# A perceiver layer with top-k cross-attention on eight cores: a reciprocal and two scaled copies moved ahead, seven fewer wide dummy matmuls, ACT's copies reordered, and two diagonal terms moved ahead of attention

**Trace summary.** One profiled execution on the slowest core, in us unless ns is written; L12 is line 12 of the kernel. 1 busy time (PEld: TensorE's weight loads), 2 busy tenths in 40 slices (PEclk: granted clock), 3 DMA queues, 4 the chain that ended last, 5 costly groups with the idle time before them and its releaser, 6 DMA issues.

```text
span 66.8 us, 1335 instructions; the slowest of 8 cores (64.0 to 66.8 us)
## 1 busy us (share of the span) xinstructions
PE 61.5 (92%) x470; PEld 42.8 (64%) x470; DVE 39.1 (59%) x136; ACT 32.1 (48%) x97; POOL 21.9 (33%) x41
## 2 busy tenths in 40 slices
PE   5989999999997999999799999999999999997830
PEld 5879756757855999455569777773243735793510
DVE  4345459999985790032948642565699907735220
ACT  3549762998439971222745460224455173452200
POOL 1009556999985022003550252003000030116110
PEclk9999999999999999999999999999998888888755
DMA  0768899999999999999700000000000000000000
GB/s 0 207 111 189 241 334 299 292 358 335 304 373 373 324 353 324 314 343 382 304 20 0 0 0 0 0 10 0 0 0 0 0 0 0 0 0 10 0 0 20
DMA packets 2124, 9.72 MB, mean 145 GB/s; under 512 B 387, under 2 KB 1028, under 8 KB 1606
## 3 DMA queue, kind: packets, MB, share of 16 engines
q1 hardware_dynamic: 1974, 9.50, 44.2%
q10 hardware_dynamic: 144, 0.14, 0.6%
HBM read 9.60 MB, written 0.03 MB: 144 GB/s over the span
## 4 chain that ended last, share of the span: by engine, by line
PE 81%; DMA 4%; ACT 4%; DVE 3%; POOL 2%; issue 1%; DVEq 0%; POOLq 0%
PE ps_y L715 10%; PE ps_y L705 7%; PE ps_score L934 6%; DMA query<-in_query 4%; PE ps_y L953 3%; PE ps_film L705 3%; PE ps_film L934 3%; PE ps L934 3%; PE ps L799 3%; PE ps_score L754 3%; PE ps L705 3%; PE ps_att L944 2%; PE ps_q L944 2%; PE ps_score L809 2%; PE ps_w L953 2%; PE ps_q L817 2%
## 5 line engine op out<-in xcount | busy, mean ns | idle before, releaser
L715 PE MATMUL ps_y<-const-bfloat16-1.0 128*128 128x512 bf16 (+1 forms) x41 | 11.7, 341 | 0.0
L705 PE MATMUL ps_y<-const-bfloat16-1.0 128*128 128x128 bf16 x79 | 8.7, 283 | 1.1 <-PEq L1313 0.8
L705 PEld LDWEIGHTS ps_y<-const-bfloat16-1.0 128*128 128x128 bf16 x79 | 7.5, 135 | 2.0 <-issue 1.0
L1004 ACT ACT_TABLE_LOAD x5 | 6.4, 1283 | 1.2 <-PEq L1313 1.1
L1161 POOL TENSOR_TENSOR rsz<-msz,halfneg 128x1 f32<-128x1 f32 x4 | 2.3, 568 | 12.9 <-ACT junk L1128 12.9
L715 PEld LDWEIGHTS ps_y<-const-bfloat16-1.0 128*128 128x128 bf16 x41 | 5.2, 132 | 1.8 <-issue 0.9
L934 PE MATMUL ps_score<-wg,hT 128*64 128x512 f32 x16 | 4.6, 660 | 0.1
L630 DVE SCALAR_TENSOR_TENSOR sg<-th,ps_score 128x512 f32<-128x512 f32 x4 | 2.7, 685 | 3.0 <-ACT th L1118 3.0
L1118 ACT ACTIVATE th<-ps_score,rhalf 128x512 f32<-128x512 f32 x4 | 2.7, 687 | 2.8 <-PE ps_score L934 1.9
L490 DVE MATCH_REPLACE8 R<-top,R 128x512 f32<-128x512 f32 x6 | 4.0, 676 | 0.0
L486 DVE MAX8 top<-R 128x8 f32<-128x512 f32 x6 | 3.9, 680 | 0.0
(11 more groups left out here) (301 smaller groups left out, 145.8 us busy)
## 6 DMA issues: line engine op xcount, KB each, us to landing
wg<-in_wg SPq DMA_DIRECT2D x1, 2048.0 KB, 14.6
wu<-in_wu SPq DMA_DIRECT2D x1, 2048.0 KB, 21.2
wd<-in_wd SPq DMA_DIRECT2D x1, 2048.0 KB, 25.6
wpack<-in_wpack SPq DMA_DIRECT2D x1, 1076.0 KB, 8.8
rows<-in_rows SPq DMA_DIRECT2D x1, 580.0 KB, 9.4
ctxT<-in_ctxT SPq DMA_DIRECT2D x2, 192.0 KB, 4.5
ctxG<-in_ctxG SPq DMA_DIRECT2D x1, 384.0 KB, 8.8
w<-in_w SPq DMA_DIRECT2D x1, 256.0 KB, 5.3
```

Source lines behind the costliest of these rows:

```text
L705: mm(idle[:, 0:P], unit, unit, start=True, stop=True)
L715: mm(ps_y[:, 0:width], unit, many[:, 0:width], start=True, stop=True)
L1004: a(nothing[:, n:n + 1], ones[:, 0:1], func)
```

**Timings so far.**

- median of 3 runs: 68.47 us (67.91 to 68.52)
- the profiled execution's own time: 68.9 us
- its span, slowest of 8 cores: 66.8 us (64.0 to 66.8)
- PE busy: 61.5 us, 92%
- DVE / ACT / POOL busy: 39.1 / 32.1 / 21.9 us
- chain that ended last, by engine: PE 81%, DMA 4%, ACT 4%, DVE 3%, POOL 2%
- wide dummies (L715): 41 matmuls, 10% of the chain
- granted TensorE clock, share of full, 0 to 45 us: 1.00
- the same, 45 to 60 us, and from 60 us: 0.87, 0.65

**Computes.**

```python
# block 1: 4 heads of 32, top 32 of 512 context rows, mean over heads
scores = einsum('bthd,bghd->bhtg', Q, K) / sqrt(32)
topv, topi = top_k(scores, 32)
attn = zeros_like(scores).at[..., topi].set(softmax(topv))
c_t = einsum('btg,bgd->btd', attn.mean(axis=1), V)
x = layernorm(x_text, g_norm_in, b_norm_in)
scale_in, shift_in = split(c_t @ W_film_in + b_film_in, 2)
x = x * (1.0 + mod_gate * scale_in) + mod_gate * shift_in
# s4d: the taps depend on weights alone
A = A_re + 1j * A_im;  C = C_re + 1j * C_im;  dtA = exp(log_dt)[:, None] * A
dC = C * (exp(dtA) - 1.0) / A
K = 2.0 * einsum('dn,dnl->dl', dC, exp(dtA[:, :, None] * arange(L))).real
y = irfft(rfft(x) * rfft(K)) + x * D_skip
y = y * (1.0 + mod_gate * scale_out) + mod_gate * shift_out
xt = x_text + y
# then layernorm, gelu MLP, layernorm; block 2: quantized attention; block 3: 8 experts, top 2
```

**Change tried.** The reciprocal of |A|^2 goes ahead of the first MAX8, and POOL computes its input first. ACT makes `Gb` after the low angles instead of after the high ones. PE issues fewer wide dummies: seven fewer ahead of the spectrum matmul, net. On ACT, the copy of PT goes ahead of the first exponentials, the denominators and the first selector go ahead of other copies, and the copies of attnT stand around that of wvf. The terms `negS0` and `D_skip` are issued ahead of attention, as matmuls with 32 columns of weights of which 31 are zero, into another part of the bank.

```diff
-        half = sb("half", [1, 1])
+        half = sb("half", [1, T])
-        negS0 = sb("negS0", [P, 1])
+        negS0 = sb("negS0", [P, T])
...
 # DVE
+            dve.wait_ge(s["s4_sum"], 1)
+            v.reciprocal(inv[:], squared_A[:]).then_inc(s["s4_inv"], 1)
...
             largest(0, 0, scores(0))
-            dve.wait_ge(s["s4_sum"], 1)
-            v.reciprocal(inv[:], squared_A[:]).then_inc(s["s4_inv"], 1)
             strike(0, 0, ps_score[0][:, :])
...
 # PE
             keep_busy(2)
-            searched(1, 2, 2)
+            searched(1, 2)
...
-            searched(4, 5)
+            searched(4, 4)
...
-            searched(6, 6, 2)
-            searched(7, 7)
+            searched(5, 5)
             pe.wait_ge(s["s4_P"], 1)
...
-            searched(8, 9)
+            searched(7, 7)
             pe.wait_ge(s["s4_P"], 2)
...
             last.then_inc(s["s4_PT"], 1)
-            keep_busy(1)
+            searched(8, 9)
...
-            searched(11, 11)
             for i in range(2):
                 pe.wait_ge(s["s4_Z"], 2 + i)
...
                 last.then_inc(s["s4_ZT"], 1)
-                keep_busy(2)
+                keep_busy(1)
+            searched(12, 13)
             pe.wait_ge(s["s4_PT_sb"], 1)
             pe.wait_ge(s["s4_ZT_sb"], 2)
...
             last.then_inc(s["s4_sums"], 1)
+            pe.wait_ge(s["s4_Gb"], 1)
+            pe.wait_ge(s["in_row0"], 16)
+            mm(ps_KT[0:T, 3 * D:], negS0[:], ident, start=True, stop=False)
+            mm(ps_KT[0:T, 3 * D:], half[:], first_row("D_skip"), start=False, stop=False)
...
             pe.wait_ge(s["s4_own"], 1)
             for b in range(BASE):
-                mm(ps_KT[b * T:(b + 1) * T, 0:D], own_stride, taps_own[:, b]..., start=True, stop=(b > 0))
-            pe.wait_ge(s["s4_Gb"], 1)
-            pe.wait_ge(s["in_row0"], 16)
-            mm(ps_KT[0:1, 0:D], negS0[:], ident, start=False, stop=False)
-            mm(ps_KT[0:1, 0:D], half[:], first_row("D_skip"), start=False, stop=True).then_inc(s["s4_KT"], 1)
-            keep_busy(1)
+                last = mm(ps_KT[b * T:(b + 1) * T, 3 * D:], own_stride, taps_own[:, b]..., start=(b > 0), stop=True)
+            last.then_inc(s["s4_KT"], 1)
...
             mm(ps_fin[0:TOK, 0:2 * D], uT[:], wvf[:, 0:2 * D], start=True, stop=True).then_inc(s["film_in_ready"], 1)
+            keep_busy(1)
             pe.wait_ge(s["s4_KT_sb"], 1)
...
             last.then_inc(s["s4_KF"], 1)
-            keep_busy(1)
 # ACT
             angles(0, LOW)
+            act.wait_ge(s["s4_G"], 1)
+            a(Gb[:, 0, :], Ga[:, 1, :], ACT.Copy)
+            a(Gb[:, 1, :], Ga[:, 0, :], ACT.Copy, scale=-1.0, accum_out=negS0[:, 0:1]).then_inc(s["s4_Gb"], 1)
...
             load_table(ACT.Exp)
-            act.wait_ge(s["s4_G"], 1)
-            (the same two copies)
...
+            copy(PT, ps_PT, "s4_PT", "s4_PT_sb")
             exponentials(0)
-            copy(PT, ps_PT, "s4_PT", "s4_PT_sb")
+            denominator(0)
             turned_powers(0)
-            denominator(0)
             turned_powers(1)
             exponentials(1)
+            selector(0)
             denominator(1)
-            selector(0)
             selector(1)
+            copy(attnT[:, 0], ps_score[0], "attn_ready", "attnT_sb")
             copy(wvf[0:DV, :], ps_film[0:DV, :], "wvf_ready", "wvf_sb", scale=...)
+            copy(attnT[:, 1], ps_score[1], "attn_ready", "attnT_sb", 2)
             (xt0 and xn0)
-            for b in range(BC):
-                copy(attnT[:, b], ps_score[b], "attn_ready", "attnT_sb", b + 1)
 # POOL
+            step(aa = s4[:, 0:2] * s4[:, 0:2])
+            squared_A = aa[:, 0] + aa[:, 1]   -> s4_sum
             pool.wait_ge(s["s4_turn"], 1)
             kfr[:, HIGH, :] = turns * powers  -> s4_kfr
             step(ca); graw[:, 0]; graw[:, 1]
-            step(aa = s4[:, 0:2] * s4[:, 0:2])
             pool.wait_ge(s["s4_kround"], 1)
             kang[:, HIGH, :] = kfr - kround   -> s4_kang
-            squared_A = aa[:, 0] + aa[:, 1]   -> s4_sum
             pool.wait_ge(s["s4_inv"], 1)
             Ga = graw * inv                   -> s4_G
```

More of the change, by code:

```diff
@@ L453, in _ @@
             v.memset(mean_col[:], 1.0 / D)
-            v.memset(half[:], 0.5)
+            v.memset(half[:, 0:1], 0.5)
+            v.memset(half[:, 1:], 0.0)
+            v.memset(negS0[:, 1:], 0.0)
             v.memset(ZT[0:NS, :, 0, :], 1.0)
@@ L830, in _ @@
             for b in range(BASE):
-                mm(ps_KT[b * T:(b + 1) * T, 0:D], own_stride, taps_own[:, b].rearrange("p g d -> p (g d)"), start=True, stop=(b > 0))
-            pe.wait_ge(s["s4_Gb"], 1)
-            pe.wait_ge(s["in_row0"], 16)
-            mm(ps_KT[0:1, 0:D], negS0[:], ident, start=False, stop=False)
-            mm(ps_KT[0:1, 0:D], half[:], first_row("D_skip"), start=False, stop=True).then_inc(s["s4_KT"], 1)
-            keep_busy(1)
+                last = mm(ps_KT[b * T:(b + 1) * T, 3 * D:], own_stride, taps_own[:, b].rearrange("p g d -> p (g d)"), start=(b > 0), stop=True)
+            last.then_inc(s["s4_KT"], 1)
             pe.wait_ge(s["uT_sb"], 1)
@@ L1041, in _ @@
             load_table(ACT.Exp)
-            act.wait_ge(s["s4_G"], 1)
-            a(Gb[:, 0, :], Ga[:, 1, :], ACT.Copy)
-            a(Gb[:, 1, :], Ga[:, 0, :], ACT.Copy, scale=-1.0, accum_out=negS0[:]).then_inc(s["s4_Gb"], 1)
             magnitudes(HIGH)
@@ L1072, in selector @@
                 a(headsel[:, b, :], sel_masked[:, b, :], ACT.Copy, scale=rden[:, b:b + 1]).then_inc(s["headsel_ready"], 1)
+            copy(PT[:].rearrange("p b d -> p (b d)"), ps_PT[:, :], "s4_PT", "s4_PT_sb")
             exponentials(0)
-            copy(PT[:].rearrange("p b d -> p (b d)"), ps_PT[:, :], "s4_PT", "s4_PT_sb")
+            denominator(0)
             turned_powers(0)
-            denominator(0)
             turned_powers(1)
             exponentials(1)
+            selector(0)
             denominator(1)
-            selector(0)
             selector(1)
+            copy(attnT[:, 0].rearrange("p c t -> p (c t)"), ps_score[0][:, 0:GC * T], "attn_ready", "attnT_sb")
             copy(wvf[0:DV, :], ps_film[0:DV, :], "wvf_ready", "wvf_sb", scale=small[0:DV, SMALL["mod_gate"]])
+            copy(attnT[:, 1].rearrange("p c t -> p (c t)"), ps_score[1][:, 0:GC * T], "attn_ready", "attnT_sb", 2)
             act.wait_ge(s["xc_ready"], 1)
@@ L1087, in _ @@
             a(xn0[:], ps_w[0:TOK, D:2 * D], ACT.Copy, scale=rs_in[0:TOK, 3:4]).then_inc(s["xt0_ready"], 1)
-            for b in range(BC):
-                copy(attnT[:, b].rearrange("p c t -> p (c t)"), ps_score[b][:, 0:GC * T], "attn_ready", "attnT_sb", b + 1)
             copy(uT[0:DV, :], ps_q[0:DV, P:P + TOK], "u_ready", "uT_sb", BC)
-            copy(KT[:], ps_KT[:, 0:D], "s4_KT", "s4_KT_sb", scale=2.0)
+            copy(KT[:], ps_KT[:, 3 * D:], "s4_KT", "s4_KT_sb", scale=2.0)
             copy(KF[:].rearrange("p i d -> p (i d)"), ps_KF[:, 0:2 * D], "s4_KF", "s4_KF_sb")
@@ L1167, in _ @@
             powers = small[:, SMALL["powers"]][:, HIGH].unsqueeze(2).broadcast_to([P, NP_ - BASE, NS])
+            step(g.tensor_tensor(aa[:], s4[:, 0:2, :], s4[:, 0:2, :], ALU.mult))
+            g.tensor_tensor(squared_A[:], aa[:, 0, :], aa[:, 1, :], ALU.add).then_inc(s["s4_sum"], 1)
             pool.wait_ge(s["s4_turn"], 1)
@@ L1172, in _ @@
             g.tensor_tensor(graw[:, 0, :], ca[:, 0, 0, :], ca[:, 1, 1, :], ALU.add)
-            g.tensor_tensor(graw[:, 1, :], ca[:, 0, 1, :], ca[:, 1, 0, :], ALU.subtract)
-            step(g.tensor_tensor(aa[:], s4[:, 0:2, :], s4[:, 0:2, :], ALU.mult))
+            step(g.tensor_tensor(graw[:, 1, :], ca[:, 0, 1, :], ca[:, 1, 0, :], ALU.subtract))
             pool.wait_ge(s["s4_kround"], 1)
             g.tensor_tensor(kang[:, HIGH, :], kfr[:, HIGH, :], kround[:, HIGH, :], ALU.subtract).then_inc(s["s4_kang"], 1)
-            g.tensor_tensor(squared_A[:], aa[:, 0, :], aa[:, 1, :], ALU.add).then_inc(s["s4_sum"], 1)
             pool.wait_ge(s["s4_inv"], 1)
```

**Predicted.** Two parallel strands, PE's tap products with dummies and DVE's search, were taken to bound the stretch from scores to film matmul; shortening both brings that matmul about 1.9 us earlier, so 68.47 - 1.9 = 66.6 us, range 65.9 to 67.5 us.

**Outcome.** The kernel now needs 3.0% less time.

| | before | after |
|---|---|---|
| median | 68.38 us (67.91 to 68.52, 4 runs) | 66.43 us (66.28 to 69.04, 4 runs) |
| ratio of after to before | | 0.9695, 95% interval 0.9628 to 0.9762 |
| profiled execution's own time | 68.9 us | 66.34 us |
| span of its slowest core | 66.8 us | 63.9 us |

In some executions of either kernel the cores of one die show a lower granted clock and the time is longer (69.04 us here); the ratio leaves them out and so isn't the quotient of the two medians. By the ratio the kernel is faster by 3.05% of 68.38 us, which is 2.1 us (1.6 to 2.5 us by the interval). First the page of the kernel after.

The account below looks back on a forecast made before the run.

Parts of the forecast that it names:

- both strands have to shrink: Between scores and film matmul, PE's tap products with dummies and DVE's search both need shortening; probabilities ready near 22.0 us, 1.3 us earlier.
- The sums 1.5 us earlier: On PE, five or six fewer wide dummies ahead and earlier ZT copies let the sums start and end about 1.5 us earlier.
- 0.23 us for a wide dummy: On PE's chain each wide dummy costs 0.23 us; five or six fewer ahead of the sums are worth 1.1 to 1.4 us.
- The first denominator ahead of the ZT copies, to end DVE's idle 0.94 us: ACT serves the first denominator before the ZT copies, so DVE's idle 0.94 us ahead of the first rden goes.
- The diagonal terms cost the same in either place: On PE the two terms cost 0.20 + 0.30 us ahead of attention, and the same 0.50 us is gone behind it.
- The film matmul 1.9 us earlier: The film matmul comes about 1.9 us earlier, and spectrum, product, MLP and experts behind it move along.
- The clock falling where dummies are fewer: PE gaps lower the granted clock ahead of the MLP, matmuls there take twice as long: 69.5 us; slower by over 1% got 0.04.

**Why the prediction held, and which of its terms did not.**

**The time.** 66.6 us was forecast, in a range of 65.9 to 67.5 us; 66.43 us was measured. The forecast gain was 1.9 us and the ratio gives 2.1 us, with 1.6 to 2.5 us inside its interval. Starts below are counted from the first MAX8, with which DVE's search begins, and are medians of the 8 profiled cores unless a core is named; a time "in the span" is counted from the first instruction.

**The main cause.** PE takes its work in program order. Ahead of the sums of the tap products it has to pass its dummies and a second group of P matmuls, which needs a product (t2) that POOL makes from DVE's reciprocal. The group starts at the later of the two: PE past its dummies, or t2 ready. Before, it started 7.35 us behind the first MAX8; after, 5.67 us, and these 1.68 us are nearly all of the 1.78 us by which the spectrum matmul of x came earlier (19.97 to 18.19 us). The slowest profiled core of each kernel shows it, first core 7 of the kernel before (POOL's t2, PE's second group):

```profile
14.78 1.27 POOL L1199 TENSOR_TENSOR t<-Z,Gb 128x512 f32<-128x512 f32 x1
16.89 1.05 PE L782 MATMUL ps_q<-const,t 128*128 128x128 f32 x8
```

then core 0 of the kernel after, whose first MAX8 starts 0.25 us later:

```profile
13.72 1.27 POOL L1200 TENSOR_TENSOR t<-Z,Gb 128x512 f32<-128x512 f32 x1
15.83 1.05 PE L783 MATMUL ps_q<-const,t 128*128 128x128 f32 x8
```

In both, t2 is ready 0.84 us before PE takes it (16.05 against 16.89 us and 14.99 against 15.83 us in the span), so PE's own queue sets the start. But it could move from 7.07 to 5.76 us behind the first MAX8 only because t2 came forward too, from 6.23 to 4.92 us: in the new kernel with a late reciprocal the core with the latest score has t2 ready at 6.24 us and starts the group at 6.29. The whole gain needs fewer dummies and an early reciprocal together. With the dummies cut alone in the old kernel t2 was ready at 6.65 us and the group started at 6.71 us, now held by t2, and the spectrum matmul came 0.86 us earlier. With the reciprocal moved alone t2 was ready at 5.53 us and the group started at 6.98 us, held by the dummies, and the spectrum matmul came 0.37 us earlier. The whole change brought 1.78 us, although the moved diagonal terms cost it 0.39 us. From the other side, the new kernel lost 1.68 us with the old dummies (median 68.94 us, ratio to the old kernel 1.0039) and 1.11 us with the reciprocal, POOL's order and Gb back as they were (its times, 67.52 to 70.74 us, can't be told from the old kernel's beside it). The Trainium skill, page "PSUM — Partial Sum Buffer", section "Engine vs sequencer instructions", states that matmuls start and complete in program order; the traces agree: in one core of the old kernel with only the reciprocal moved, t2 was ready at 14.25 us in the span and was served at 16.19, behind five dummies and the first group.

**That DVE's search holds PE as well, so that "both strands have to shrink".** This was right in form, and named the wrong coupling. The prediction set DVE's search, with the last probabilities at its end, beside PE, and gave it little slack. After the change those probabilities start at 22.02 us in the span, the moment at which they were forecast to be ready, and end at 22.71, because the second denominator follows the second exponentials on ACT. It costs nothing: the chain has the second batch's attention, the first to read them, begin between 23.79 and 24.15 us. Before the change they were ready at 23.32 us and read from between 24.17 and 24.54 us on, so there too they had slack. The strand that held PE runs through the reciprocal and POOL to t2.

**The sums 1.5 us earlier.** Met: in the slowest profiled core of each kernel they start 11.40 and 9.91 us behind the first MAX8, 1.49 us apart.

**0.23 us for a wide dummy.** Met: seven put back cost 1.68 us, 0.24 us each.

**The first denominator ahead of the ZT copies, to end DVE's idle 0.94 us.** The idle time is gone, but this was not what ended it: with ACT's old order put back DVE doesn't wait there either, and with the new order and the old dummies it waits 0.45 to 0.62 us. It was off the path in any case. The whole new order on ACT is worth 0.22 us.

**The diagonal terms cost the same in either place.** This term failed. The prediction took 0.20 + 0.30 us for them ahead of attention and the same 0.50 us back behind it. They took 0.34 + 0.33 us in front, with 32 columns of weights, and the first attention matmul behind them took 0.34 us instead of 0.14. With them put back behind attention, in their old form, the spectrum matmul came 0.39 us earlier.

**The film matmul 1.9 us earlier.** Between the slowest profiled core of each kernel it is 18.26 - 16.83 = 1.43 us, for the median core 1.77 us. In the slowest cores the 0.39 us of the diagonal terms are most of the shortfall of 0.47 us. The difference between the cores is one the prediction didn't see: where the scores come early, DVE reached the old reciprocal before POOL had made its input, and the search stood still. Core 0 of the old kernel, whose first MAX8 starts at 8.02 us in the span (DVE's timeline):

```profile
8.02 0.70 DVE L486 MAX8 top<-ps_score 128x8 f32<-128x512 f32 x1 [0.17 <-PE ps_score L754]
9.49 0.55 DVE L507 RECIPROCAL inv<-squared_A 128x64 f32<-128x64 f32 x1 [0.77 <-POOL squared_A L1177]
```

That wait put its spectrum matmul at 20.28 us, where the cores with late scores have 19.70. The slowest core, with its first MAX8 at 9.82 us in the span, shows no such wait, and the prediction read only that core. So the number was met in part by luck, with two errors of opposite sign: 0.39 us too much was hoped of the diagonal terms, and up to 0.58 us that the early cores gain beyond the late ones was left out.

**The clock falling where dummies are fewer.** It didn't happen in the profiled execution: up to 58 us every core shows 1.00. One of the four executions of the new kernel took 69.04 us, near the 69.5 us of that scenario, with a core at a mean clock of 0.925. It has no trace, and the old kernel has such cores too (19 of 256 under 0.93, against 1 of 32), so nothing ties it to the removed dummies.

**What stays open.** The stretch up to the spectrum matmul explains 1.4 to 1.8 us; the ratio says 2.1, and so do the cores at full clock (64.3 to 62.2 us). Nothing behind that matmul got faster at an equal clock: from there to the end of the span the profiled cores with a mean clock of 0.96 or more (2 before, 8 after) took 35.5 to 35.6 us in both kernels. The cores of the old kernel at 0.935 to 0.949 took 36.8 to 37.3 us for it. Cores below 0.96 made up 53 of 104 and 118 of 152 in two sets of executions of the old kernel and 7 of 32 of the new one. But the new kernel with a late reciprocal, which has as few dummies, shows 64 of 80, and with the diagonal terms back 22 of 40. Whether the change makes the lowered clock rarer, and whether it moves the first MAX8, wasn't isolated.

**What to carry to other kernels.**

Dummy matmuls that are meant to keep the clock up are work in an in-order queue: count those that stand ahead of a useful matmul whose operands are ready, and price each by the chain (0.24 us here). Cutting them pays only down to the moment the operands arrive (0.86 us here, of the 1.68 us they cost), so the producer has to be moved forward in the same change. Read such waits on more than the profiled core, since an order of instructions that costs nothing where the input is late can stall an engine where it is early.

Moving a small matmul out of a late stage isn't free if it then takes longer and so does its new neighbour (1.01 us for the two terms and their neighbour here, against 0.64); put it back alone and look.

**What the runs showed of the hardware that was not expected.**

**The chain can name the wrong releaser.** The page of the new kernel gives DVE 18% of the chain, through MAX8 and MATCH_REPLACE8 up to 17.80 us, where ACT's first exponential starts. That exponential needs only the first round of the search, done at 11.57 us, 6 us before. ACT's timeline in the same core shows what came just ahead of it:

```profile
16.92 0.60 ACT L998 ACTIVATE PT<-ps_q 128x512 f32<-128x512 f32 x1 [1.24 <-PE ps_q L783]
17.42 0.28 ACT L1055 ACTIVATE negmax<-top,negscale_x 128x1 f32<-128x1 f32 x1
17.80 0.75 ACT L1058 ACTIVATE ps_score<-ps_score,negmax,scale_x 128x512 f32<-128x512 f32 x1
```

It waited for ACT's own PT copy and for negmax, and so for PE.

**The granted clock can fall while PE is busy.** Core 4 of the kernel with the diagonal terms back (busy us of each engine, then the granted clock, DMA share, GB/s):

```profile
35.00:37.00 2.00, 2.00 (x21) 1.56 (x20) 1.74 (x10) 1.66 (x3) 0.62 (x2) 1.00 0.00 0
37.00:39.00 2.00, 2.00 (x19) 1.70 (x17) 0.22 (x1) 0.22 (x1) 1.07 (x2) 0.77 0.00 0
39.00:41.00 2.00, 2.00 (x11) 1.32 (x10) 0.80 (x4) 0.00 (x0) 0.00 (x0) 0.50 0.00 0
41.00:43.00 2.00, 2.00 (x19) 1.88 (x19) 0.81 (x5) 0.41 (x2) 0.00 (x0) 0.50 0.00 0
```

The clock went from its upper level, 2.4 GHz, to 1.2 GHz with PE busy 2.00 of 2.00 us before and behind, mostly in narrow dummies and small matmuls. From the residual sum (xt) to the first expert matmul this core took 15.63 us, where core 5 of the same execution, at 1.00 throughout that stretch, took 13.34: 2.3 us. It is a loss like the one that the prediction feared, but it came behind the MLP's matmuls, in block 2, and in one core only. Of the 64 profiled cores one more has a mean clock under 0.93, core 4 of the new kernel with the late reciprocal, and it fell in the same stretch (0.71 between 38 and 43 us, 0.61 between 43 and 48, PE busy 5.00 of 5.00 us in both). What made the clock fall there and not in the other cores is not shown.
